# State-space output: residual added on TensorE, sum copied and squared on ScalarE, output weights centred once

### What is the reference?

```python
z = sigmoid(x @ Wz + bz);  x_ssm = x @ Wx + bx
Bm, C = x @ WB + bB, x @ WC + bC
dt = softplus(x @ Wdt + bdt)
# over the tokens t, for every channel d and state n:
h = exp(dt * A) * h + x_ssm * dt * Bm
y = (h * C).sum(n)
out = (y * z) @ Wout + bout
x3 = layernorm(x2 + out)       # x2 is itself the result of a layer norm
```

### Which lines change?

TensorE adds the residual: the projection begins with a product of the identity and the four residual blocks, into the same bank. ScalarE copies the sum out of PSUM and makes the sums of squares, with the operation Square and its accumulator. The weights and the bias of the output projection are made zero-mean on the chip, once, so that the sum has mean zero (x2 has mean zero by its own layer norm); means and shifts fall away.

```diff
-def project(pe, out, f, xT, w, bias, ones):
-    pe.matmul(out, ones[:], bias.unsqueeze(1).broadcast_to([K3, HC, P]), start=True, stop=False, skip_group_check=True)
+def project(pe, out, f, xT, w, bias, ones, plus=None):
+    if plus is not None:
+        ident, rows = plus
+        pe.matmul(out, ident[:], rows[:, HC * f:HC * f + HC, :].rearrange("p c d -> p (c d)"), start=True, stop=False,
+                  skip_group_check=True)
+    pe.matmul(out, ones[:], bias.unsqueeze(1).broadcast_to([K3, HC, P]), start=plus is None, stop=False, skip_group_check=True)
...
+            def centre_out():
+                w_out, b_out = keep["w_out"], rows32[:, 1, :]
+                dve.tensor_reduce(out_mean[:, 0:1], w_out[:], AX.X, ALU.add).then_inc(out_centred, 1)
+                dve.tensor_reduce(out_mean[0:96, 1:2], b_out, AX.X, ALU.add).then_inc(out_centred, 1)
+                dve.wait_ge(out_centred, 2)
+                dve.tensor_scalar(out_mean[:, 0:1], out_mean[:, 0:1], 1.0 / P, None, ALU.mult).then_inc(out_centred, 1)
+                dve.tensor_scalar(out_mean[0:96, 1:2], out_mean[0:96, 1:2], 1.0 / P, None, ALU.mult).then_inc(out_centred, 1)
+                dve.wait_ge(out_centred, 4)
+                dve.tensor_scalar(w_out[:], w_out[:], out_mean[:, 0:1], None, ALU.subtract).then_inc(out_centred, 1)
+                dve.tensor_scalar(b_out, b_out, out_mean[0:96, 1:2], None, ALU.subtract).then_inc(out_centred, 1)
+                dve.wait_ge(out_centred, 6)
...
+                    centre_out()
                     split_rows(keep["rows"], rows32, 0)
...
-                if n == 7 and 2 <= b < BATCH:
-                    shift_mean(b - 2)
...
-                if n == 13 and b == BATCH - 1:
-                    shift_mean(b - 1)
...
-                project(pe, side, f, yzT, keep["w_out"], keep["rows"][:, 1, :], keep["ones"]).then_inc(out_raw, 1)
+                project(pe, side, f, yzT, keep["w_out"], keep["rows"][:, 1, :], keep["ones"],
+                        plus=(ident, x_all[:, o])).then_inc(out_raw, 1)
...
+            def copy_out(o, f):
+                act.wait_ge(out_raw, 2 * o + f + 1)
+                wait(act, x3_ready, CH * (o - 1))
+                act.activation(res[:, o % 2, HC * f:HC * f + HC, :].rearrange("p c d -> p (c d)"), side,
+                               ACT.Copy).then_inc(res_made, 1)
+
+            def sum_squares(o, f):
+                act.wait_ge(res_made, 2 * o + f + 1)
+                wait(act, veps_ready, o)
+                for c in range(HC * f, HC * f + HC):
+                    wait(act, summed, CH * o + c - HC + 1)
+                    act.activation(squares[:, c % HC, :], res[:, o % 2, c, :], ACT.Square,
+                                   accum_out=ss[:, c:c + 1]).then_inc(summed, 1)
+
             def inverse_std(o):
-                act.wait_ge(mv_ready, CH * o + CH)
-                act.activation(log_var[:], mv[:, :, 1], ACT.Ln, bias=eps[:]).then_inc(veps_ready, 1)
+                act.wait_ge(summed, CH * o + CH)
+                act.activation(log_var[:], ss[:], ACT.Ln, bias=eps[:], scale=1.0 / P).then_inc(veps_ready, 1)
...
             def normalise(o, cs):
-                act.wait_ge(shift_part, 2 * o + 2)
+                act.wait_ge(rstd_ready, o + 1)
                 for c in cs:
-                    act.activation(x_all[:, o, c, :], res[:, o % 2, c, :], ACT.Identity, scale=rstd[:, c:c + 1],
-                                   bias=shift[:, c:c + 1]).then_inc(x3_ready, 1)
+                    act.activation(x_all[:, o, c, :], res[:, o % 2, c, :], ACT.Copy,
+                                   scale=rstd[:, c:c + 1]).then_inc(x3_ready, 1)
...
+                if n in (7, 8) and b:
+                    copy_out(b - 1, n - 7)
...
+                if 1 <= b < BATCH - 1 and n in (14, 15):
+                    sum_squares(b - 1, n - 14)
+                if b == BATCH - 1 and n in (9, 10):
+                    sum_squares(b - 1, n - 9)
...
             def other_work(b, n):
-                if n == 0 and 2 <= b < BATCH:
-                    sum_up(b - 2, 1)
-                elif n == 2 and 1 <= b < BATCH:
+                if n == 2 and 1 <= b < BATCH:
                     gate_y(b - 1)
-                elif n == 5 and 2 <= b:
-                    aggregate(b - 2)
-                elif n in (7, 8) and b:
-                    add_x2(b - 1, n - 7)
-                elif n in (7, 8):
+                elif n in (7, 8) and b == 0:
                     sum_up_x2(n - 7)
...
-                elif n == 13 and 1 <= b < BATCH - 1:
-                    sum_up(b - 1, 0)
-                elif n in (9, 10) and b == BATCH - 1:
-                    sum_up(b - 1, n - 9)
-                elif n == 11 and b == BATCH - 1:
-                    aggregate(b - 1)
```

More of the change, by code:

```diff
@@ L375, in attention_phase @@
         w_mean, row_mean = sb("w_mean", [P, BLOCKS]), sb("row_mean", [96, BLOCKS])
+        out_mean = sb("out_mean", [P, 2])
         mask32, mask, ident16 = sb("mask32", [P, P]), sb("mask", [P, P], BF16), sb("ident16", [P, P], BF16)
@@ L451, in attention_phase @@
         rows_centred = sem("rows_centred")
+        out_centred = sem("out_centred")
         block = ctx.enter_context(nc.Block())
@@ L967, in ssm_phase @@
         h, hc = sb("h", [P, 4, T]), sb("hc", [P, 4, T])
-        stats, mv = sb("s_stats", [P, CH, 6]), sb("s_mv", [P, CH, 2])
+        squares, ss = sb("s_squares", [P, HC, P]), sb("s_ss", [P, CH])
         eps, log_var, l_log_var = sb("s_eps", [P, 1]), sb("s_log_var", [P, CH]), sb("l_log_var", [P, CH])
-        rstd, shift = sb("s_rstd", [P, CH]), sb("s_shift", [P, CH])
+        rstd = sb("s_rstd", [P, CH])
         l_stats, l_mv = sb("l_stats", [P, CH, 6]), sb("l_mv", [P, CH, 2])
@@ L1008, in ssm_phase @@
         summed = sem("s_summed")
-        mv_ready = sem("s_mv_ready")
         veps_ready = sem("s_veps_ready")
         rstd_ready = sem("s_rstd_ready")
-        shift_part = sem("s_shift_part")
         x3_ready = sem("s_x3_ready")
@@ L1071, in add_dt @@
                 pool.tensor_tensor(dt[:, (b + 1) % 2], dt[:, (b + 1) % 2], mag[:], ALU.add).then_inc(dt_ready, 1)
[L1073 to L1077, removed]
             def shift_mean_x2():
@@ L1291, in copy_yz @@
                 act.activation(yzT[:, half(f)], side, ACT.Copy).then_inc(yzT_copied, 1)
+            def copy_out(o, f):
[10 more added lines that the diff above has]
+                                   accum_out=ss[:, c:c + 1]).then_inc(summed, 1)
             def inverse_std(o):
-                act.wait_ge(mv_ready, CH * o + CH)
-                act.activation(log_var[:], mv[:, :, 1], ACT.Ln, bias=eps[:]).then_inc(veps_ready, 1)
+                act.wait_ge(summed, CH * o + CH)
+                act.activation(log_var[:], ss[:], ACT.Ln, bias=eps[:], scale=1.0 / P).then_inc(veps_ready, 1)
                 act.wait_ge(veps_ready, o + 1)
                 wait(act, x3_ready, CH * o)
-                wait(act, shift_part, 2 * o)
                 act.activation(rstd[:], log_var[:], ACT.Exp, scale=-0.5).then_inc(rstd_ready, 1)
@@ L1405, in gate_y @@
                 dve.tensor_tensor(yz[:], y[:], z[:, o % 2], ALU.mult).then_inc(yz_ready, 1)
[L1407 to L1412, removed]
             def make_u(b, f):
@@ L1419, in make_u @@
                                          in1=dt[:, (b + 1) % 2, half(f)], op0=ALU.add, op1=ALU.mult).then_inc(u_made, 1)
[L1421 to L1431, removed]
             def sum_up_x2(f):
```

### What does the profiler show before the change?

How to read it: one execution, slowest core, us unless ns; L and a number is a source line. 1 busy time by engine, 2 the same in 40 slices (tenths; PEclk the granted TensorE clock), 3 DMA queues, 4 the chain that set the end, 5 groups by cost and what they waited for, 6 DMA issues and landing times. The chain is left out here.

```text
span 973.0 us, 14051 instructions
## 1 busy us (share of the span) xinstructions
PE 769.4 (79%) x4492; PEld 579.2 (60%) x4492; DVE 750.1 (77%) x1375; ACT 522.3 (54%) x824; POOL 644.0 (66%) x530
## 2 busy tenths in 40 slices
PE   6899999999975376777667777776776678989985
PEld 5787777788753134455454645554455456868764
DVE  3467767767756559998898998989989976777774
ACT  3344444444445344845766566576665434566666
POOL 0215334532523489999798999989999943666765
PEclk9999999999987558887988877798877759999998
DMA  4000000000002798999899899999989800010111
GB/s 117 2 22 23 22 0 22 22 10 12 0 0 61 167 252 218 219 236 231 211 220 229 217 224 235 224 221 220 223 222 223 207 22 1 1 33 23 34 33 54
DMA packets 48424, 114.65 MB, mean 118 GB/s; under 512 B 4910, under 2 KB 22705, under 8 KB 48372
## 3 DMA queue, kind: packets, MB, share of 16 engines
q1 hardware_dynamic: 48372, 114.01, 47.6%
HBM read 98.26 MB, written 15.73 MB: 117 GB/s over the span
## 5 line engine op out<-in xcount | busy, mean ns | idle before, releaser
L1059 POOL TENSOR_TENSOR xb_sb<-u_sb,bn_sb 128x1024 f32<-128x1024 f32 x128 | 299.4, 2355 | 37.6 <-DVE h_sb L1392 30.8
L1392 DVE TENSOR_TENSOR_SCAN h_sb<-decays,xb_sb 128x1024 f32<-128x1024 f32 x128 | 291.9, 2281 | 9.5 <-POOL xb_sb L1059 7.9
L1245 ACT ACTIVATE decays<-dt_sb,a_neg_sb 128x1024 f32<-128x1024 f32 x128 | 142.3, 1113 | 102.1 <-DVE h_sb L1392 101.2
L1122 PE MATMUL y<-ident_sb,hc_sb 128*128 128x128 f32 x1024 | 178.5, 335 | 3.5 <-POOL hc_sb L1066 2.3
L1122 PEld LDWEIGHTS y<-ident_sb,hc_sb 128*128 128x128 f32 x1024 | 161.1, 177 | 28.5 <-issue 19.8
L1111 PE MATMUL side<-bc_sb,pick_sb 96*128 96x512 bf16 x160 | 76.9, 480 | 86.1 <-DVE hc_sb L1399 86.0
L1399 DVE TENSOR_TENSOR hc_sb<-h_sb,side 128x512 f32<-128x512 f32 x160 | 106.9, 668 | 27.2 <-PE side L1111 14.4
L1066 POOL TENSOR_TENSOR hc_sb<-h_sb,cn_sb 128x1024 f32<-128x1024 f32 x48 | 113.1, 2357 | 5.2 <-PE y L1122 5.2
L1111 PEld LDWEIGHTS side<-bc_sb,pick_sb 96*128 96x128 bf16 x160 | 16.9, 106 | 131.6 <-DVE hc_sb L1399 125.5
L727 ACT ACTIVATE probs_sb<-score,negmax_sb 128x128 f32<-128x128 f32 (+3 forms) x64 | 47.4, 741 | 78.4 <-DVE negmax_sb L758 78.3
L509 POOL TENSOR_SCALAR var_eps_sb<-mv_sb 128x8 f32<-128x8 f32 x15 | 4.1, 275 | 126.8 <-DVE mv_sb L814 126.2
(11 more groups left out here) (225 smaller groups left out, 1636.6 us busy)
## 6 DMA issues: line engine op xcount, KB each, us to landing
bn_sb<-rows_bc SPq DMA_DIRECT2D x128, 512.0 KB, 6.8
cn_sb<-rows_bc SPq DMA_DIRECT2D x48, 512.0 KB, 6.7
rows_bc<-rows_f_sb SPq DMA_DIRECT2D x8, 1408.0 KB
xin_sb<-L_attn_x SPq DMA_DIRECT2D x8, 512.0 KB, 3.3
out<-out_sb SPq DMA_DIRECT2D x16, 256.0 KB, 2.2
q_sb<-q SPq DMA_DIRECT2D x1, 384.0 KB
scale_sb<-scale SPq DMA_DIRECT2D x1, 384.0 KB
lora_a_sb<-lora_a SPq DMA_DIRECT2D x1, 96.0 KB
```

Source lines behind the costliest of these rows:

```text
L1059: pool.tensor_tensor(xb[:, g % DEEP, :], u[:, b % 2], bn[:, g % DEEP, :], ALU.mult).then_inc(xb_ready, 1)
L1122: mm = pe.matmul(y[:, chunk(c)], hc[:, g % 4, chunk(c)], ident[:], is_transpose=True, start=n == 0 and c % HC == 0, stop=n == N - 1, skip_ ...
L1245: act.activation(decays[:, T * (g % 2):T * (g % 2) + T], dt[:, b % 2], ACT.Exp, scale=a_neg[:, n:n + 1]).then_inc(a_ready, 1)
L1392: dve.tensor_tensor_scan(h[:, g % 4, :], decays[:, T * (g % 2):T * (g % 2) + T], xb[:, g % DEEP, :], 0.0, ALU.mult, ALU.add).then_inc(scan ...
```

### What were the times without the change?

| what | before |
|---|---|
| time, median of 3 (range) | 969.8 us (967.01 to 970.5) |
| profiled execution: time, span | 974.8 us, 973.0 us |
| TensorE, matmuls / weight loads | 769.4 us (79%) / 579.2 us (60%) |
| VectorE | 750.1 us (77%) |
| ScalarE | 522.3 us (54%) |
| GpSimd | 644.0 us (66%) |
| mean DMA traffic over the span | 118 GB/s |
| first and last scan of the state-space stage start at | 329.4 us, 793.3 us |

### Did it help?

The edit hardly moved the run time (-0.49%).

The changed kernel takes 966.76 us (median of 12 runs, 962.51 to 971.18), the kernel before in the same runs 970.11 us (967.01 to 973.54). The ratio is 0.9951 with a 95% interval of 0.9933 to 0.997, which is 2.9 to 6.5 us.

The account below looks back on a forecast made before the run. VectorE sets the pace until GpSimd (54.2 us a batch) or DMA (54 to 55) limits. Gains of some 9 us in batches 2 to 6, 1 in batch 1, 2 to 3 in the last: 12.5 less 2.5, about 10; 960 us, range 951 to 968.

Parts of the forecast that it names:

- VectorE sets the pace and everything taken from it counts at first: State-space stage: GpSimd's idle time waits for VectorE's scan, so work taken from VectorE shortens the batch until the next limit.
- the 5 us a batch: Steady batch: additions, their waiting, statistics and aggregates taken from VectorE, 5.7 us summed, some 5 us where neighbours overlap.
- 57.1 us: Length of a state-space batch before the change: 16 steps of 3.57 us, from GpSimd's 70 products in 250 us.
- the next limit: Steady batches: GpSimd's 54.2 us or the DMA engines' 54 to 55 us leave about 1.5 to 2 us gain each.
- 2.5 us in all for centring and the rest: Deducted from the 12.5 us gain; centring alone was to cost VectorE 1 to 2 us once.
- The slower side that the prediction named: ScalarE's waits for TensorE in steps 7 and 8 make decays late, 1 to 2 us a batch: 976 us; slower, 0.06.
- Two copies and eight squares: ScalarE, each batch: copies of about 0.6 us, squares of about 0.48 us, 5 us more on 37 of 57, held by slack.
- The last batch: End of the state-space stage: 2 to 3 us gained, as two batches' sums meet on VectorE and GpSimd has less work.

### Why was the prediction wrong in its size?

The prediction said that the kernel gains 10 us, to 960 us, within 951 to 968 us. It took 966.8 us after 970.1 us, inside the range near its edge, but with only a third of the gain by the medians and half of it between the profiled executions. The direction was right; of the reasons given for it, the ones for the steady batches were not.

**The main cause.** In a steady batch of the state-space stage (16 steps, one per state) the change gained nothing: 58.0 us before and 58.0 us after, though VectorE was busy 3.1 us less in 57 us. The statistics and aggregates that it lost, and one of the two additions, had stood between two halves of the product with C. Both halves read their row from one PSUM bank that TensorE has to refill in between, and VectorE has to wait for that with or without other work; where the aggregates stood, TensorE's refill was itself held up behind a product that waited for ScalarE. Steps 0 and 5 kept their 4.2 and 5.6 us, and step 13 won 0.13 us. VectorE's waits ahead of these products grew from 6.0 to 22.1 us in four batches. With the statistics put back into the changed kernel its steady batches still took 58.0 us, and a batch in which TensorE's clock stayed up took 55.39 us with them and 55.27 us without (and with GpSimd's addition of dt cut short). With the refill of the bank left out in four steps of both kernels the same change was worth 14.8 us (954.99 to 940.21 us) instead of 3.4 us, and the steps that had held four statistics were 0.77 us shorter by it.

The Trainium skill, in PSUM — Partial Sum Buffer, section PSUM bank collisions raise a hardware error, says that software must keep TensorE's writing and VectorE's reading of one bank apart with semaphores, guarded by the bank and not by the address. The kernel does so, and the trace agrees: TensorE's row starts 0.06 us after VectorE's half ends, at 618.30 and 618.24 us.

**The step that failed first: "VectorE sets the pace and everything taken from it counts at first".** It was read from two figures, VectorE 52.3 of 57.0 us busy and GpSimd's waits, all for VectorE's scan. Both are true, and neither says that VectorE has no gaps. It waited 18.5 us in four batches before: 12.5 us for TensorE by name, 1.0 us for its own scan, and 5.0 us for which the profile names no releaser; by the timeline they are waits for TensorE's row of C too, four of 1.24 us, each ended 0.1 us after the row was written. A piece of work that stands in the same place as such a wait is free. The sum priced the removed operations by their durations and looked for each at the engine and not at its place between two waits. The durations were too high besides: they overlap, so that four statistics take 0.86 us where 1.1 us was counted, and the 5 us a batch were 3.1 us of busy time and 0.9 us of waiting. And the steady batch itself is 58.0 us, not 57.1 us.

**The second: that the gain would stop at the next limit, GpSimd's 54.2 us a batch or the DMA engines, and leave 1.5 to 2 us in each.** The steady batch never came near that limit. With GpSimd's addition of dt cut to 8 columns, 2.1 us less in a batch, it stayed at 58.0 us, and the changed kernel's new waits are for TensorE. The limit itself was placed about right: with TensorE's residual product left out batches fell to 54.8 us, with GpSimd busy 53.4 us of them, and in the changed kernel without the four refills GpSimd was busy 98% of the time, at 54.1 us a batch in the mean.

**The third: what TensorE and ScalarE were given was counted as held by their slack, with 2.5 us in all for centring and the rest.** The addition of step 7 was the part of VectorE's work that was on the path: without it step 7 fell by 1.17 us. The product that replaced the additions gave that back in step 8, which went from 4.00 to 5.37 us, since the row of C for VectorE stands behind the residual product, the bias and the projection in TensorE's order. Without the residual product step 8 takes 4.11 us, and the kernel 954.27 us, 12.5 us less; step 8 gives about 8 us of that over seven batches, and a clock that fell at fewer steps goes with the rest. The slower side that the prediction named, late decays because ScalarE waits for TensorE, was nearly absent: 1.4 us of waits for decays in four batches. Two copies and eight squares did find room on ScalarE, and a square with its accumulator costs less than assumed.

**What was right.** The last batch was to give 2 to 3 us, because the sums of two batches meet there on VectorE. It gave 2.3 us to its last scan (52.17 to 49.88 us), and 2.2 us came back with the statistics put back there. The drain behind it was another 1.7 us shorter, which was not forecast: VectorE does the same work there, and TensorE's granted clock was 0.74 instead of 0.58. These 4 us are nearly the whole gain between the two profiled executions. Centring the weights once cost too little to see: the first scan starts at 329.67 instead of 329.41 us, and between 327.6 and 330.1 us in variants of the changed kernel that are alike up to there.

**What stays open.** Both kernels repeat 58.0 us to within 0.05 us from batch 3 on, though steps 7, 8, 10 and 13 changed; the agreement is closer than their causes. The changed kernel with the statistics put back repeats it as well: step 13 is 0.14 us longer, and steps 2 and 10, which follow stretches at the lower clock, are 0.14 us shorter together. So something, perhaps the clock, evens out small differences in a steady batch. TensorE's granted clock falls at nearly the same steps of each batch in both kernels, and no run held it fixed to tell what part of the equality it makes. The account of the steps does not need it: step 7 won and step 8 lost about the same in a last batch with other clocks too (3.38 to 2.78 us, 4.00 to 4.58 us).

### What carries over to other kernels?

Before pricing an operation that is taken from a busy engine, look at what stands on either side of it in that engine's order: if its neighbour waits for another engine's answer to the one ahead, the operation is hidden in that round trip, and taking it away buys only the wait. Work that moves to an in-order engine is priced by what stands behind it there; here 1 us of products ahead of a row that VectorE needed cost 1.3 us in each batch. The cheap look is the length of each step in both traces, not the busy share: here VectorE was 92% busy and still waited 4.6 us in each batch, right beside the work that was taken away.

### What did the runs show of the hardware that was not expected?

The granted clock of TensorE alternates within each batch, in both kernels, between two levels. Busy time of the changed kernel in two stretches close together (TensorE is the first figure, clock the third from the end):

```profile
622.00:631.00 9.00, 7.76 (x31) 5.79 (x32) 8.24 (x7) 7.36 (x21) 9.00 (x4) 0.50 1.05 236
633.00:647.00 14.00, 9.78 (x48) 5.54 (x49) 11.59 (x9) 10.30 (x14) 12.40 (x7) 1.00 0.90 206
```

and of the kernel before:

```profile
600.50:606.50 6.00, 4.58 (x18) 3.50 (x19) 6.00 (x6) 3.35 (x6) 6.00 (x4) 0.58 0.87 242
622.00:631.00 9.00, 7.59 (x30) 5.63 (x31) 9.00 (x11) 5.20 (x5) 9.00 (x4) 0.50 1.04 236
```

A clock of 0.50 is 1.2 GHz and 1.00 is 2.4 GHz. At the lower level the eight products that add up the states take 1.91 us instead of 1.04 us and the row of C 0.61 us instead of 0.38 us. The steps show it, with the same work in the same kernel: in the kernel before, step 2 takes 5.26 us in a steady batch, with the clock at 0.50 in step 1, and 4.00 us in batch 1, with the clock at 1.00 there; that batch took 55.90 us instead of 58.0 us. With the statistics left out of the kernel before, the drops came at other steps from batch to batch, and batches 2 to 6 took 55.8 to 57.9 us. That removed 0.14 us a batch by its own step and 4 to 5 us at the end of the stage, and the kernel took 11 us less. So the time of such an experiment holds a part that goes with the clock and can be larger than the work left out. The Trainium skill, TensorE: Matmul & The Clock Gate, Part 1, gives these two levels, for an idle and a busy TensorE, and says that the clock follows how busy TensorE has been recently; the trace agrees as to the levels (0.50 and 1.00 in the stretches above). Figures between them, like 0.58, belong to stretches that hold both levels.

Two prices on ScalarE differed from the prediction's estimates: a 128x128 square takes 296 ns and is followed by a read of its accumulator of 189 ns that overlaps it, so that four take 1.27 us (624.29 to 625.56 us) where 1.9 us was assumed. Copy with a scale takes 390 ns a piece where Identity with scale and bias took 478 ns.
